# Layer-1 slot lists built from products of one-hot tables, in place of indirect stores to DRAM and a reload

## The chip, the cores and the metric

One core of one Trainium2 chip runs the whole program. The metric is the device time of one execution in microseconds, the median of the runs given; lower is better.

## The reference: what is computed

Two layers work on x of 2048 tokens (32 sequences of 64) by 512 channels. Each layer first multiplies every sequence by a 64x64 matrix chosen by an index, then adds a feed-forward network's result to x. Layer 0 is a dense network with low-rank expert additions. Layer 1, cut to what matters:

```python
x = hidden_states.reshape(-1, d)
scores = jax.nn.softmax(x @ gate_w, axis=-1)
topk_w, topk_idx = jax.lax.top_k(scores, 2)
comb = jnp.zeros((T, E)).at[jnp.arange(T)[:, None], topk_idx].add(topk_w)
g = silu(einsum('td,edh->teh', x, w_gate)) * einsum('td,edh->teh', x, w_up)
routed = einsum('teh,ehd,te->td', g, w_down, comb)
shared = silu(x @ sw_gate) * (x @ sw_up) @ sw_down
out = routed + shared
```

There are 8 experts of width 352, the shared network has width 704, and each token takes 2 experts.

## The kernel before

The program is written by hand for five engines, with counting semaphores; the order of work on each engine is the order of its code. TensorE (PE) does the products, ScalarE (ACT) the activations and roundings to float32r, VectorE (DVE) the rest on PSUM, GpSimd (POOL) the low halves and the indirect transfers, and SP the queue of plain transfers. A float32 product is made of three float32r products of high and low halves.

**The shared stage of layer 1** (about 697 to 945 us of the span) handles 4 super-tiles `s` of 512 tokens (NS = 4, J = 16 tiles of 128 tokens). For each, PE runs six gate/up blocks `q` (`gate_up_shared`, 24 matmuls each, L1489 to L1491, into banks ps_h and ps_y) and four down blocks `j` (`down_shared`, 18 matmuls each, L1504 to L1506). ACT takes the silu (L839), DVE multiplies and splits (sh_g, sh_hi, sh_lo: L1211, L1215, L1217), and after each down block adds the result to acc (L1230). PE starts gate/up block i when the product of block i-2 has been taken, and a down block when the addition two blocks earlier is done (`sy_read`). Down block 0 needs every sh_lo of its super-tile. In between, steps for the next super-tile (conditioning, transposes, router logits in bank ps_u) are woven in by `rows_step`.

**Routing** is woven into super-tile 2 (NS - 2) on DVE: after block 1 softmax and first choice, after block 2 the second choice, after block 3 `count_tokens` (PE counts with two products of a mask, then prefix sums and the table of experts by tile), after block 4 `place_tokens`, which gives every (token, choice) a slot: `pos_i` is 128 x tile + lane among 40 tiles (ETAB) of 128 lanes. The sh_g of block 5 comes after it on DVE.

**The slot lists** say for each tile and lane which token (`slot_tok`) with which weight (`slot_w`). SP fills the DRAM scratch `slot_d` with padding (L508). When `pos_ok` is set, POOL sends 32 indirect stores (L667), one for each of 16 token tiles and 2 choices, each with 128 pairs (token, weight) of 8 bytes. SP waits for them (`slot_st`) and reloads the lists as 40 rows of 128 pairs (L544, `slot_tab`). DVE turns them to float after its first addition of super-tile 3 (L1237), PE transposes them in two small matmuls between down blocks 0 and 1 (L1530), and DVE writes slot_w and slot_tok (L1241, L1242, `slot_ok`).

**The routed stage** then runs 39 slot tiles: POOL gathers the tokens of a tile (L675), PE, ACT and POOL compute the expert, and POOL scatters with addition (L686). Gathers 0 and 1 wait for `slot_ok` and the last gate/up block, gathers 2 to 4 for the last down block and stand behind other POOL work. PE takes gather 0 (L1548) after its last down block. Expert weights come on SP's queue into `e_raw` (`load_expert`, L523 to L527), which shares its memory with tiles of the shared stage. Expert 0 is loaded when those are free, its first split on DVE (L1176) stands after the first addition of super-tile 3. SP's order around it:

```python
load_expert(0)
for s in range(NS - 2):
    store_acc(s)
sp.wait_ge(slot_st, 16 * 2 * J)
sp.dma_start(slot_tab[:], slot_d...).then_inc(slot_in, 16)
for s in range(NS - 2, NS):
    store_acc(s)
for e in range(1, E):
    load_expert(e)
```

The conditioning of layer 0 (L1289) multiplies 128x128 float32 weights by 128 columns; it lies at the start of the program.

## Time and profile before

| what | value |
|---|---|
| timed runs | 1238.08, 1238.96, 1240.17 us; median 1238.96 |
| profiled execution: span, first to last instruction | 1260.6 us |
| profiled execution: a time of its own | none is given beside the span |
| busy share of the span: PE, PEld, DVE, ACT, POOL | 87%, 69%, 48%, 27%, 42% |
| mean granted TensorE clock | 0.961 |
| chain that ended last | PE 46%, DVE 18%, issue 14%, DMA 7%, POOL 5%, ACT 4%, another core or an unknown queue 4% |
| 32 indirect stores to slot_d | 31.1 us busy on POOL, 972 ns each |
| mean DMA rate | 86 GB/s |

The span is one execution taken with the hardware profiler; the timed runs are others, without it. The clock is a share of 2.4 GHz. In a timeline each row is one instruction or a merged run of them; what stands in brackets is the engine's idle time before it and what ended it. PEld rows are weight loads, which overlap PE. "issue" and an unknown queue name waits for which the profile shows no releaser.

### The profile page before, as it was taken

To read this page: it belongs to the slowest core of one execution; us is meant where nothing else is said; L and a number is where in the kernel's file an instruction comes from. 1 tells how busy PE (TensorE), PEld (TensorE's weight loads), DVE (VectorE), ACT (ScalarE), POOL (GpSimd) and SP (SyncE) were. 2 spreads that over 40 slices of the span, in tenths; PEclk is the share of its full clock that TensorE was granted. 3 is DMA by queue.
4 is the path that set the end of the run, shared out by engine and by line. 5 is a ranking of instruction groups with operands and counts; after the bars stand their busy time and mean duration, and the time that the engine had idled before them with its cause. 6 is when DMAs were issued, how large, how long until landed. Compare 5 with 4: busy or idle time off the path is not lost.

```text
span 1260.6 us, 15997 instructions
## 1 busy us (share of the span) xinstructions
PE 1092.4 (87%) x5019; PEld 866.9 (69%) x5020; DVE 610.2 (48%) x838; ACT 344.0 (27%) x638; POOL 528.2 (42%) x503
## 2 busy tenths in 40 slices
PE   7839888888898888898987999998598889998996
PEld 5627666666676666676664677777377878887895
DVE  3495665765666656756657543352143330333300
ACT  2532222122222222222222211120003434444442
POOL 3752332222322323223333400006306977888984
PEclk9959999999999999999999999999699999999998
DMA  8521211114112321022213600030106455555442
GB/s 271 195 68 37 80 35 47 63 41 163 38 45 69 111 88 43 27 81 77 84 35 113 231 34 1 34 136 1 35 17 216 82 120 141 131 137 137 77 69 39
DMA packets 52073, 108.77 MB, mean 86 GB/s; under 512 B 10296, under 2 KB 11688, under 8 KB 51016
## 3 DMA queue, kind: packets, MB, share of 16 engines
q1 hardware_dynamic: 35464, 79.82, 19.1%
q0 software_dynamic: 13408, 25.61, 10.6%
q10 hardware_dynamic: 3168, 2.90, 0.8%
q8 instruction: 20, 0.33, 0.1%
q14 instruction: 13, 0.11, 0.0%
HBM read 80.70 MB, written 27.62 MB: 86 GB/s over the span
## 4 chain that ended last, share of the span: by engine, by line
PE 46%; DVE 18%; issue 14%; DMA 7%; POOL 5%; ACT 4%; another core or an unknown queue 4%; SPq 0%; DVEq 0%; PEldq 0%; POOLq 0%; PEld 0%; ACTq 0%
DMA out_x<-yt,slot_tok 7%; DVE g_lo L1015 6%; PE ps_u L1361 5%; PE ps_y L1354 4%; DVE h L1005 3%; ACT h L798 3%; PE ps_y L1355 3%; PE ps_y L1356 3%; POOL xg L675 2%; PE ps_h L1489 2%; PE ps_h L1490 2%; PE ps_y L1491 2%; PE ps_y L1490 2%; PE ps_y L1489 2%
## 5 line engine op out<-in xcount | busy, mean ns | idle before, releaser
L579 POOL TENSOR_TENSOR w_hl<-w_raw,w_hl 128x64 fp32r<-128x64 f32 x66 | 29.8, 451 | 403.7 <-ACT w_hl L757 403.4
L1354 PE MATMUL ps_y<-w_hi,g_hi 128*128 (+1 forms) x256 | 109.9, 429 | 67.8 <-DVE g_lo L1015 67.8
L1005 DVE TENSOR_TENSOR h<-h,wb 128x512 f32<-128x512 f32 x64 | 45.3, 708 | 185.1 <-ACT h L798 185.1
L581 POOL TENSOR_TENSOR w_hl<-w_raw,w_hl 128x640 fp32r<-128x640 f32 x66 | 121.3, 1838 | 0.0
L1354 PEld LDWEIGHTS ps_y<-w_hi,g_hi 128*128 128x128 f32 x256 | 49.3, 193 | 102.4 <-issue 77.4
L798 ACT ACTIVATE h<-ps_h,bias 128x512 f32<-128x512 f32 x64 | 44.0, 687 | 215.8 <-PE ps_h L1344 215.8
L1355 PE MATMUL ps_y<-w_lo,g_hi 128*128 (+1 forms) x256 | 102.8, 401 | 0.0
L1356 PE MATMUL ps_y<-w_hi,g_lo 128*128 (+1 forms) x256 | 102.4, 400 | 0.0
L1321 PE MATMUL ps_h<-xt_hi,w_hl 128*128 128x512 f32 x256 | 101.3, 396 | 0.5 <-issue 0.5
L1322 PE MATMUL ps_h<-xt_lo,w_hl 128*128 128x512 f32 x256 | 101.2, 395 | 0.0
L1323 PE MATMUL ps_h<-xt_hi,w_hl 128*128 128x512 f32 x256 | 101.2, 395 | 0.0
L1176 DVE CAST eg_hi<-e_raw 128x2816 fp32r<-128x2816 f32 x8 | 15.3, 1914 | 161.6 <-PE ps_y L1592 149.1
L667 POOL DMA_INDIRECT slot_d<-pay,pos_i x32 | 31.1, 972 | 142.9 <-DVE pay L1166 133.5
L686 POOL DMA_INDIRECT out_x<-yt,slot_tok x39 | 74.3, 1905 | 32.2 <-DMA out_x<-yt,slot_tok 17.0
L1013 DVE TENSOR_TENSOR g_lo<-h,g_hi 128x512 fp32r<-128x512 f32 x64 | 85.7, 1340 | 0.0
L795 ACT ACTIVATE h<-ps_h,bias 128x512 f32<-128x512 f32 x64 | 43.9, 686 | 140.0 <-PE ps_h L1331 140.0
L1015 DVE TENSOR_TENSOR g_lo<-h,g_hi 128x512 fp32r<-128x512 f32 x64 | 81.6, 1274 | 0.0
L675 POOL DMA_INDIRECT xg<-xc_d,slot_tok x39 | 49.0, 1255 | 47.7 <-DVE slot_tok L1242 41.3
L1211 DVE TENSOR_TENSOR sh_g<-sh_s,ps_y 128x512 f32<-128x512 f32 x24 | 16.5, 687 | 101.6 <-ACT sh_s L839 101.5
L692 POOL TENSOR_TENSOR xg_lo<-xg_f,xg_hi 128x512 fp32r<-128x512 f32 x39 | 58.1, 1490 | 9.0 <-ACT xg_f L857 7.0
L1562 PE MATMUL ps_h<-eg_hi,xg_hi 128*128 x156 | 53.3, 342 | 5.6 <-issue 3.8
L1356 PEld LDWEIGHTS ps_y<-w_hi,g_lo 128*128 128x128 f32 x256 | 49.3, 192 | 11.9
(277 smaller groups left out, 2768.9 us busy)
## 6 DMA issues: line engine op xcount, KB each, us to landing
w_raw<-in_w1b SPq DMA_DIRECT2D x66, 353.0 KB, 3.0
e_raw<-in_wgu SPq DMA_DIRECT2D x8, 1408.0 KB
x_in<-in_x SPq DMA_DIRECT2D x4, 1024.0 KB, 7.2
xres<-in_x SPq DMA_DIRECT2D x4, 1024.0 KB, 6.8
x_d<-xres SPq DMA_DIRECT2D x4, 1024.0 KB, 4.6
acc<-x_d SPq DMA_DIRECT2D x4, 1024.0 KB, 7.8
xc_d<-xc SPq DMA_DIRECT2D x4, 1024.0 KB, 5.0
e_raw<-in_wdn SPq DMA_DIRECT2D x8, 512.0 KB
```

The costliest lines, as they stand in the source:

```text
L581: nc.gpsimd.tensor_tensor(w_hl[u][:, WT + ER:2 * WT], w_raw[u][:, 0:WT - ER], w_hl[u][:, 0:WT - ER].bitcast(F32), ALU.subtract).then_inc(w ...
L686: pool.indirect_dma_start(out=out, in_=yt[t % 2][:], in_offset=None, out_offset=bass.IndirectOffsetOnAxis(ap=slot_tok[:, t:t + 1], axis=0) ...
L798: nc.scalar.activation(h1[u][:], ps_h[:, u, :], ACT.Gelu_apprx_tanh, bias=b)\
L1005: tt(h1[u][:], h1[u][:], wb[:, v, 1, :], ALU.mult).then_inc(gch, 1)
L1013: tt(g1_lo[u][:], h1[u][:], g1_hi[u][:].bitcast(F32), ALU.subtract).then_inc(gch, 1)
L1015: tt(g_lo[u][:], h0[u][:], g_hi[u][:].bitcast(F32), ALU.subtract).then_inc(g_done, 1)
L1321: mm(ps_h[:, u, :], w_chunk(u, 0, c), xt_hi[v][:, c, :], start=(c == 0), stop=False)
L1322: mm(ps_h[:, u, :], w_chunk(u, 0, c), xt_lo[v][:, c, :], start=False, stop=False)
L1323: mm(ps_h[:, u, :], w_chunk(u, 1, c), xt_hi[v][:, c, :], start=False, stop=False)
L1354: mm(ps_y[:, j, :], g_hi[u][:, cols], sl(w2_hi), **kw)
L1355: mm(ps_y[:, j, :], g_hi[u][:, cols], sl(w2_lo), **kw)
L1356: last = mm(ps_y[:, j, :], g_lo[u][:, cols], sl(w2_hi), **kw)
```

## The change

Nothing goes to DRAM for the lists. A slot's token and weight are sums over all (token, choice) pairs of lane one-hot x (tile one-hot x value), and only one pair hits a slot, so 32 matmuls accumulate all lists in one PSUM bank (ps_u, second half): weights are the lane one-hot of a token tile (`oh_lane`, 128x128), the moving operand holds three values for each of 40 tiles (`oh_vals`, 120 columns). The values are token minus N minus lane (`carry`) and the weight's high and low halves; `slot_tok` adds the row's padding number, so empty slots get N + lane as before.

DVE makes the tables in two passes of 16 token tiles, one for each choice: `one_hots(0)` after block 5 of super-tile 2, `one_hots(1)` after the third addition of super-tile 2. PE runs `slot_sums(0)` after down block 1 of super-tile 2 and `slot_sums(1)` after gate/up block 0 of super-tile 3. DVE's `slot_lists` comes after block 1 of super-tile 3. The tables lie in memory of the shared stage's raw tiles, which e_raw covers later, so `load_expert(0)` waits for both sums (`oh_mm`).

```diff
--- before.py
+++ after.py
@@ -48,7 +48,7 @@
     xt_lo_d = scr("xt_lo_d", (NS - 2, P, DC * SUP))
     wrow_d = scr("wrow_d", (2 * J, P))
     xc_d = scr("xc_d", (N + P, D))
-    slot_d = scr("slot_d", (ETAB * P, 2), I32)
+
     x1_d = scr("x1_d", (N, D))
 
     with ExitStack() as top:
@@ -162,9 +162,15 @@
         etab_g = sb("etab_g", [P, ETAB])
         etab = sb("etab", [P, ETAB], I32)
         last_tile = sb("last_tile", [P, E + 2], I32)
-        pay = sb("pay", [P, 2, J, 2], I32)
-        slot_tab = sb("slot_tab", [ETAB, P, 2], I32)
-        slot_f = sb("slot_f", [ETAB, 2, P])
+        lane = sb("lane", [P, P])
+        pad_row = sb("pad_row", [P, 1])
+        tok_f = sb("tok_f", [P, J])
+        pos_f = sb("pos_f", [P, 2, J])
+        at_tile = sb("at_tile", [P, 2, J])
+        at_lane = sb("at_lane", [P, 2, J])
+        carry = sb("carry", [P, 2, J])
+        w1k_hi = sb("w1k_hi", [P, 2, J], F32R)
+        w1k_lo = sb("w1k_lo", [P, 2, J])
         slot_tok = sb("slot_tok", [P, ETAB], I32)
         slot_w = sb("slot_w", [P, ETAB])
 
@@ -172,6 +178,12 @@
         sb = tensors(shared)
         sg_hi = sb("sg_hi", [P, DC, 2, SH * P], F32R)
         sg_lo = sb("sg_lo", [P, DC, 2, SH * P], F32R)
+        slots = ExitStack()
+        oh = tensors(slots)
+        oh_lane = oh("oh_lane", [P, J, P], F32R)
+        oh_vals = oh("oh_vals", [P, J, 3, ETAB], F32R)
+        oh_tile = oh("oh_tile", [P, J, ETAB])
+        slots.close()
         s_raw = [sb(f"s_raw{u}", [P, 2 * SH * P]) for u in range(2)]
         xc = sb("xc", [P, TPS, D])
         xs_hi = [sb(f"xs_hi{u}", [P, DC, SUP], F32R) for u in range(2)]
@@ -504,8 +512,7 @@
             for dst in (xc_d, out):
                 for h in range(2):
                     sp.dma_start(dst[N:N + P, h * (D // 2):(h + 1) * (D // 2)], zero32).then_inc(zero_st, 16)
-            sp.wait_ge(slot_set, 3)
-            sp.dma_start(slot_d.rearrange("(t p) o -> t p o", p=P), slot_tab[:]).then_inc(slot_z_st, 16)
+
             for s in range(NS):
                 if s == 1:
                     sp.wait_ge(x1_st, 16 + 16 * NS)
@@ -531,18 +538,14 @@
             sp.wait_ge(xt1_done, DC * NS)
             sp.wait_ge(xc_st, 16 * NS)
             sp.wait_ge(xs_lo_done, DC * NS)
+            sp.wait_ge(oh_mm, 2)
             load_expert(0)
 
             def store_acc(s):
                 sp.wait_ge(sy_read, (s + 1) * TPS)
                 sp.dma_start(out[s * SUP:(s + 1) * SUP, :].rearrange("(j p) n -> p j n", p=P),
                              acc[:, s * TPS:(s + 1) * TPS, :]).then_inc(out_st, 16)
-            for s in range(NS - 2):
-                store_acc(s)
-
-            sp.wait_ge(slot_st, 16 * 2 * J)
-            sp.dma_start(slot_tab[:], slot_d.rearrange("(t p) o -> t p o", p=P)).then_inc(slot_in, 16)
-            for s in range(NS - 2, NS):
+            for s in range(NS):
                 store_acc(s)
             for e in range(1, E):
                 load_expert(e)
@@ -633,8 +636,10 @@
             through(pool, l0_over, 5)
 
 
-            nc.gpsimd.iota(slot_tab[:, :, 0], pattern=[[1, P]], base=N, channel_multiplier=0).then_inc(slot_set, 1)
-            nc.gpsimd.memset(slot_tab[:, :, 1], 0).then_inc(slot_set, 1)
+            nc.gpsimd.iota(lane[:], pattern=[[1, P]], base=0, channel_multiplier=0,
+                           allow_small_or_imprecise_dtypes=True).then_inc(slot_set, 1)
+            nc.gpsimd.iota(pad_row[:], pattern=[[1, 1]], base=N, channel_multiplier=1,
+                           allow_small_or_imprecise_dtypes=True).then_inc(slot_set, 1)
             nc.gpsimd.iota(etile[:], pattern=[[1, ETAB]], base=0, channel_multiplier=0,
                            allow_small_or_imprecise_dtypes=True).then_inc(slot_set, 1)
             for n in range(2, DC + SH // 2):
@@ -660,13 +665,6 @@
                 hi, lo, raw = shared_halves(n)
                 nc.gpsimd.tensor_tensor(lo, raw, hi.bitcast(F32), ALU.subtract).then_inc(sd_lo_done, 1)
 
-            pool.wait_ge(slot_z_st, 16)
-            pool.wait_ge(pos_ok, 1)
-            for k in range(2):
-                for j in range(J):
-                    pool.indirect_dma_start(out=slot_d, in_=pay[:, k, j, :], in_offset=None,
-                                            out_offset=bass.IndirectOffsetOnAxis(ap=pos_i[:, k, j:j + 1], axis=0))\
-                        .then_inc(slot_st, 16)
 
 
             def gather(t):
@@ -1105,9 +1103,7 @@
                     tt(mask16[:], q1["oh0"][:], q1["oh1"][:], ALU.add).then_inc(mask_ok, 1)
 
             def count_tokens():
-                for k in range(2):
-                    nc.vector.tensor_copy(pay[:, k, :, 0], tok_id[:])
-
+                nc.vector.tensor_scalar(tok_f[:], tok_id[:], float(N), None, ALU.subtract)
                 dve.wait_ge(cnt_done, 1)
                 tot = ps_u[:, 0, P:2 * P].rearrange("p (j e) -> p j e", e=E)
                 link(nc.vector.tensor_copy(rank[:], ps_u[:, 0, 0:P].rearrange("p (j e) -> p j e", e=E)))
@@ -1158,12 +1154,42 @@
                 link(tt(ca[:], ca[:], tot, ALU.subtract))
                 link(tt(ca[:], ca[:], rank[:], ALU.add))
                 link(tt(ca[:], ca[:], xb_[:].unsqueeze(1).to_broadcast([P, J, E]), ALU.add))
+                nc.vector.tensor_copy(w1k_hi[:], w1k[:])
                 for k, oh in ((0, oh0), (1, oh1)):
                     link(tt(rank[:], ca[:], oh, ALU.mult))
-                    last = nc.vector.tensor_reduce(c1["m" if k else "s"][:], rank[:], AX.X, ALU.add)
-                    link(last)
-                    link(nc.vector.tensor_copy(pos_i[:, k, :], c1["m" if k else "s"][:]))
-                nc.vector.tensor_copy(pay[:, :, :, 1].bitcast(F32), w1k[:]).then_inc(pos_ok, 1)
+                    link(nc.vector.tensor_reduce(pos_f[:, k, :], rank[:], AX.X, ALU.add))
+                link(nc.vector.tensor_copy(pos_i[:], pos_f[:]))
+                link(nc.vector.tensor_single_scalar(pos_i[:], pos_i[:], 7, ALU.logical_shift_right))
+                link(nc.vector.tensor_copy(at_tile[:], pos_i[:]))
+                link(nc.vector.scalar_tensor_tensor(out=at_lane[:], in0=at_tile[:], scalar=-float(P), in1=pos_f[:],
+                                                    op0=ALU.mult, op1=ALU.add))
+                tt(w1k_lo[:], w1k[:], w1k_hi[:].bitcast(F32), ALU.subtract)
+                link(tt(carry[:], tok_f[:].unsqueeze(1).to_broadcast([P, 2, J]), at_lane[:], ALU.subtract))
+
+            def one_hots(k):
+
+                if k == 0:
+                    dve.wait_ge(sd_lo_done, SH // 2)
+                    dve.wait_ge(xc_st, 16 * NS)
+                    dve.wait_ge(xt1_done, DC * NS)
+                else:
+                    dve.wait_ge(oh_mm, 1)
+                def over(col, n):
+                    return col[:, k, :].unsqueeze(2).to_broadcast([P, J, n])
+
+                link(tt(oh_tile[:], etile[:].unsqueeze(1).to_broadcast([P, J, ETAB]), over(at_tile, ETAB),
+                        ALU.is_equal))
+                tt(oh_lane[:], lane[:].unsqueeze(1).to_broadcast([P, J, P]), over(at_lane, P), ALU.is_equal)\
+                    .then_inc(oh_ok, 1)
+                for n, val in enumerate((carry[:], w1k_hi[:].bitcast(F32), w1k_lo[:])):
+                    tt(oh_vals[:, :, n, :], oh_tile[:], over(val, ETAB), ALU.mult).then_inc(oh_ok, 1)
+
+            def slot_lists():
+
+                dve.wait_ge(oh_mm, 2)
+                nc.vector.tensor_scalar(slot_tok[:], ps_u[:, 1, 0:ETAB], pad_row[:, 0:1], None, ALU.add)
+                link(nc.vector.tensor_copy(slot_w[:], ps_u[:, 1, ETAB:2 * ETAB]))
+                tt(slot_w[:], ps_u[:, 1, 2 * ETAB:3 * ETAB], slot_w[:], ALU.add).then_inc(slot_ok, 1)
 
 
             def split_expert(e, u, k):
@@ -1224,22 +1250,18 @@
                         counts = count_tokens()
                     if (s, q) == (NS - 2, ROUTE_AT + 3):
                         place_tokens(*counts)
+                    if (s, q) == (NS - 2, ROUTE_AT + 4):
+                        one_hots(0)
+                    if (s, q) == (NS - 1, 1):
+                        slot_lists()
                 for j in range(TPS):
                     dve.wait_ge(sy_done, s * TPS + j + 1)
                     a = acc[:, s * TPS + j, :]
                     tt(a, ps_y[:, 2 + j % 2, :], a, ALU.add).then_inc(sy_read, 1)
                     if rows_step_after_down(s, j):
                         rows_step(*rows_step_after_down(s, j))
-                    if (s, j) == (NS - 1, 0):
-                        dve.wait_ge(slot_in, 16)
-                        for k in range(2):
-                            src = slot_tab[:, :, k]
-                            last = nc.vector.tensor_copy(slot_f[:, k, :], src.bitcast(F32) if k else src)
-                        last.then_inc(slot_cv, 1)
-                    if (s, j) == (NS - 1, 1):
-                        dve.wait_ge(slot_tr, 1)
-                        nc.vector.tensor_copy(slot_w[:], ps_u[:, 1, ETAB:2 * ETAB])
-                        nc.vector.tensor_copy(slot_tok[:], ps_u[:, 1, 0:ETAB]).then_inc(slot_ok, 1)
+                    if (s, j) == (NS - 2, 2):
+                        one_hots(1)
                     if s == NS - 1:
                         if j == 0:
                             dve.wait_ge(e_in, 48)
@@ -1506,6 +1528,14 @@
                     last = mm(o, sh_lo[:, q, cols], sd_hi[:, q, :], start=False, stop=(q == SH - 1))
                 last.then_inc(sy_done, 1)
 
+            def slot_sums(k):
+
+                pe.wait_ge(oh_ok, 4 * (k + 1))
+                for j in range(J):
+                    last = mm(ps_u[:, 1, 0:3 * ETAB], oh_lane[:, j, :], oh_vals[:, j].rearrange("p k t -> p (k t)"),
+                              start=(k == 0 and j == 0), stop=(k == 1 and j == J - 1))
+                last.then_inc(oh_mm, 1)
+
             for k in range(ROWS_STEPS):
                 rows_step(0, k)
                 keep_warm(ps_h[:, 0, :], 2)
@@ -1520,16 +1550,14 @@
                         mask_row = mask16[:].rearrange("p j e -> p (j e)")
                         mm(ps_u[:, 0, 0:P], tri[:], mask_row, start=True, stop=True)
                         mm(ps_u[:, 0, P:2 * P], ones16[:], mask_row, start=True, stop=True).then_inc(cnt_done, 1)
+                    if (s, q) == (NS - 1, 0):
+                        slot_sums(1)
                 for j in range(TPS):
                     down_shared(s, j)
                     if rows_step_after_down(s, j):
                         rows_step(*rows_step_after_down(s, j))
-                    if (s, j) == (NS - 1, 0):
-                        pe.wait_ge(slot_cv, 1)
-                        for k in range(2):
-                            last = nc.tensor.transpose(ps_u[:, 1, k * ETAB:(k + 1) * ETAB], slot_f[:, k, :],
-                                                       ident[0:ETAB, 0:ETAB])
-                        last.then_inc(slot_tr, 1)
+                    if (s, j) == (NS - 2, 1):
+                        slot_sums(0)
 
 
             pe.wait_ge(etab_ok, 1)
```

Line numbers of the changed program differ (L1526 to L1528 there are L1504 to L1506 here, L1237 to L1243 are L1211 to L1217, L1260 is L1230).

DVE, from the sh_g of block 5 of super-tile 2 on. Before:

```order
L1166 COPY pay<-w1k 128x32 [waits rch]
L1211 TENSOR_TENSOR sh_g<-sh_s,ps_y 128x512 [waits slo_done,sil_done]
L1215 CAST sh_hi<-sh_g 128x512 [waits sy_done,mul_done]
L1217 TENSOR_TENSOR sh_lo<-sh_g,sh_hi 128x512 [waits shi_done]
L1230 TENSOR_TENSOR acc<-ps_y,acc 128x512 [waits sy_done] x4
```

In the changed program, with the end of placing:

```order
L1161 CAST pos_i<-pos_f 128x32 [waits rch]
L1162 TENSOR_SCALAR pos_i<-pos_i 128x32 [waits rch]
L1163 CAST at_tile<-pos_i 128x32 [waits rch]
L1164 SCALAR_TENSOR_TENSOR at_lane<-at_tile,pos_f 128x32 [waits rch]
L1166 TENSOR_TENSOR w1k_lo<-w1k,w1k_hi 128x32 [waits rch]
L1167 TENSOR_TENSOR carry<-tok_f,at_lane 128x32
L1237 TENSOR_TENSOR sh_g<-sh_s,ps_y 128x512 [waits slo_done,sil_done,rch]
L1241 CAST sh_hi<-sh_g 128x512 [waits sy_done,mul_done]
L1243 TENSOR_TENSOR sh_lo<-sh_g,sh_hi 128x512 [waits shi_done]
L1180 TENSOR_TENSOR oh_tile<-etile,at_tile 128x640 [waits xt1_done,xc_st,sd_lo_done]
L1182 TENSOR_TENSOR oh_lane<-lane,at_lane 128x2048 [waits rch]
L1185 TENSOR_TENSOR oh_vals<-oh_tile,carry 128x16x40
```

More operations stand before the sh_g, and five large ones (three writes of oh_vals) between the sh_lo and the additions.

PE, from the end of down block 1 of super-tile 2, in the changed program:

```order
L1526 MATMUL ps_y<-sd_hi,sh_hi 128x512
L1527 MATMUL ps_y<-sd_lo,sh_hi 128x512
L1528 MATMUL ps_y<-sd_hi,sh_lo 128x512
L1535 MATMUL ps_u<-oh_vals,oh_lane 128x120 [waits oh_ok]
L1535 MATMUL ps_u<-oh_vals,oh_lane 128x120 x15
L1526 MATMUL ps_y<-sd_hi,sh_hi 128x512 [waits sy_read]
```

Sixteen products stand between down blocks 1 and 2, which followed each other directly; the same sixteen rows come again after gate/up block 0 of super-tile 3.

SP, the loads and stores around expert 0. Before:

```order
L523 DMA e_raw<-in_wgu 128x4x704 [waits xc_st,xs_lo_done,xt1_done,sd_lo_done]
L525 DMA e_raw<-in_wdn 128x2x512
L527 DMA e_raw<-in_wdn 96x512
L538 DMA out_x<-acc 128x4x512 [waits sy_read] x2
L544 DMA slot_tab<-slot_d 40x256 [waits slot_st]
L538 DMA out_x<-acc 128x4x512 [waits sy_read] x2
```

In the changed program:

```order
L530 DMA e_raw<-in_wgu 128x4x704 [waits xs_lo_done,xc_st,oh_mm,xt1_done,sd_lo_done]
L532 DMA e_raw<-in_wdn 128x2x512
L534 DMA e_raw<-in_wdn 96x512
L546 DMA out_x<-acc 128x4x512 [waits sy_read] x4
L530 DMA e_raw<-in_wgu 128x4x704 [waits e_done]
```

The reload is gone, and the first load, with all stores behind it, waits for the products.

## Rows read from the trace of the kernel before

**Rows 1.** The page's first line: span and instructions.
```profile
span 1260.6 us, 15997 instructions
```

**Rows 2.** Windows of the shared stage: us, busy us (xcount) of each engine, PEclk, DMA share, GB/s.
```profile
871.00:879.00 8.00, 8.00 (x37) 6.61 (x36) 0.69 (x1) 0.00 (x0) 6.17 (x7) 1.00 0.02 1
879.00:898.00 19.00, 6.95 (x13) 2.85 (x11) 0.00 (x0) 0.00 (x0) 14.06 (x15) 0.61 0.02 1
```

**Rows 3.** Timeline of PE, last super-tile: start us, us, line, shapes [idle before <-releaser].
```profile
878.78 0.39 PE L1491 MATMUL ps_h<-xs_hi,sg_lo 128*128 128x512 f32 x1
879.37 0.40 PE L1489 MATMUL ps_y<-xs_hi,sg_hi 128*128 128x512 f32 x1 [0.20 <-issue]
...
896.87 0.58 PE L1491 MATMUL ps_y<-xs_hi,sg_lo 128*128 128x512 f32 x1 [1.51 <-issue]
903.29 0.80 PE L1489 MATMUL ps_h<-xs_hi,sg_hi 128*128 128x512 f32 x1 [5.84 <-DVE sh_g L1211]
...
907.17 0.40 PE L1489 MATMUL ps_h<-xs_hi,sg_hi 128*128 128x512 f32 x1
```

**Rows 4.** Timelines of ACT and of DVE in the same stretch.
```profile
901.92 0.60 ACT L839 ACTIVATE sh_s<-ps_h 128x512 f32<-128x512 f32 x1 [48.09 <-remote]
...
873.77 0.69 DVE L1230 TENSOR_TENSOR acc<-ps_y,acc 128x512 f32<-128x512 f32 x1 [6.11 <-remote]
```

**Rows 5.** Timeline of POOL: the first and the last of the 32 indirect stores.
```profile
856.79 1.12 POOL L667 DMA_INDIRECT slot_d<-pay,pos_i  x1 [133.49 <-DVE pay L1166]
...
896.37 0.97 POOL L667 DMA_INDIRECT slot_d<-pay,pos_i  x1 [0.30 <-issue]
```

**Rows 6.** DMA queues in 862:865, in 832:835 and in 879:903: packets, MB, share of 16 engines.
```profile
q8 instruction: 1, 0.02, 5.8%
...
q8 instruction: 1, 0.02, 1.9%
...
q1 hardware_dynamic: 438, 0.84, 11.1%
q0 software_dynamic: 483, 0.02, 1.6%
```

**Rows 7.** Timeline of PE between the first two down blocks of the last super-tile.
```profile
930.75 0.39 PE L1506 MATMUL ps_y<-sd_hi,sh_lo 128*128 128x512 f32 x1
932.19 0.31 PE L1530 MATMUL ps_u<-ident,slot_f 40*128 40x40 f32 x2 [1.05 <-DVE slot_f L1237]
932.43 0.50 PE L1504 MATMUL ps_y<-sd_hi,sh_hi 128*128 128x512 f32 x1
```

**Rows 8.** Timeline of DVE: two operations of placing, and the last sh_lo of super-tile 2.
```profile
854.67 0.17 DVE L1165 CAST pos_i<-c_s 128x16 int32<-128x16 f32 x1
...
855.73 0.18 DVE L1166 COPY pay<-w1k 128x32 f32<-128x32 f32 x1
...
857.00 0.69 DVE L1217 TENSOR_TENSOR sh_lo<-sh_g,sh_hi 128x512 fp32r<-128x512 f32 x1
```

**Rows 9.** Timeline of PE, super-tile 2: last products of down block 0, start of block 2.
```profile
857.75 0.50 PE L1504 MATMUL ps_y<-sd_hi,sh_hi 128*128 128x512 f32 x1 [1.22 <-DVE sh_lo L1217]
...
862.69 0.39 PE L1504 MATMUL ps_y<-sd_hi,sh_hi 128*128 128x512 f32 x1
```

**Rows 10.** Timeline of DVE: tensor_tensor of 320, 2816 and 1024 elements.
```profile
847.98 0.49 DVE L1136 TENSOR_TENSOR etab<-etile,ex_b 128x320 f32<-128x320 f32 x1
...
933.70 3.09 DVE L1179 TENSOR_TENSOR eg_lo<-e_raw,eg_hi 128x2816 fp32r<-128x2816 f32 x1
...
941.53 1.22 DVE L1185 TENSOR_TENSOR ed_lo<-e_raw,ed_hi 128x1024 fp32r<-128x1024 f32 x1
```

**Rows 11.** Timeline of PE, conditioning of layer 0.
```profile
26.97 3.73 PE L1289 MATMUL ps_y<-bd,x_in 128*128 128x128 f32 x32
```

**Rows 12.** Expert 1: its load on SP's queue, and its first use on DVE.
```profile
946.14 0.51 SPq L523 DMA_DIRECT2D e_raw<-in_wgu  x1
...
958.20 2.61 DVE L1176 CAST eg_hi<-e_raw 128x2816 fp32r<-128x2816 f32 x1 [12.50 <-DMA e_raw<-in_wdn]
```

More of the change, by code:

```diff
@@ L287, in adaln_ffn @@
         cnt_done = sem("cnt_done")
-        pos_ok = sem("pos_ok")
         etab_ok = sem("etab_ok")
         slot_set = sem("slot_set")
-        slot_z_st = sem("slot_z_st")
         zero_st = sem("zero_st")
-        slot_st = sem("slot_st")
-        slot_in = sem("slot_in")
-        slot_cv = sem("slot_cv")
-        slot_tr = sem("slot_tr")
+        oh_ok = sem("oh_ok")
+        oh_mm = sem("oh_mm")
         slot_ok = sem("slot_ok")
```

## The prediction

> **What bounds the kernel now.** I read the page first and set its span, 1260.6 us [rows 1], against the timed runs: median 1238.96 us, 1238.08 to 1240.17. The span runs from the first instruction to the last and is already 21.6 us longer than the median, so the profiled execution holds at least that much that the timed ones don't. Every price below comes from it; they are applied to the median only after asking what the surplus is.
>
> The chain of waits names TensorE in the shared stage of layer 1, and one piece, 48 us put down to an unknown queue, that fits no work. The windows show it [rows 2]: from 871 to 879 us PE is busy throughout at full clock, from 879 to 898 it has 13 matmuls at a mean granted clock of 0.61, that is between its two levels of 1.2 and 2.4 GHz after so little work. One by one [rows 3]: matmuls that follow each other every 0.227 us come 1 to 3.5 us apart from 879, and the row at 903.29 opens the third gate/up block of the last super-tile. The first block begins at 870.85 and a block is 24 matmuls, 24 x 0.227 = 5.44 us, so it was due at 870.85 + 2 x 5.44 = 881.73: 21.56 us late. The next nine intervals last until 907.17, 3.88 us where 9 x 0.227 = 2.04 are normal, 1.84 us for the clock. **The hole is 23.4 us.** ScalarE and VectorE are held as well [rows 4]: the silu at 901.92 had its input at about 876.7, and the addition at 873.77 started some 3 us after its matmuls.
>
> The hole lies inside the 32 indirect stores, 1.27 us apart from 856.79 to 897.3 [rows 5]. Is it their price? The transfers say it isn't starvation of data [rows 6]: between 879 and 903 us the software queue fills 1.6% of the DMA engines' time, and no instruction packet is under way. The last such packet for PE started between 862 and 865, took 5.8% of 16 x 3 us = 2.8 us against 0.9 us for the one before (1.9%), and had landed long before the hole.
>
> So take the hole out: 1260.6 - 23.4 = 1237.2 us, and the timed median is 1.8 us above that, room for what lies around a span. **I read the hole as belonging to the profiled execution, not to the timed ones**: if all of it were in the timed runs, 21.6 us of slowdown would have to lie elsewhere in the profile, and I see no such place. I infer this from two numbers, the trace doesn't show it; the first two rivals are what follows if it is wrong.
>
> **The change part by part**, on the timeline without the hole, where PE's order of work is the path.
>
> *Stores, reload, two transposes out.* The 40.5 us of POOL lie beside PE's work. Without the hole gate/up ends near 903.5 and the first down block near 907.6, while the stores end at 897.3 and the reload some 4 us later. POOL has nothing else to do, so the stores' going gives nothing. On PE the two transposes stand between down blocks [rows 7]: 930.75 to 932.43 is 1.68 us where 0.23 is normal. **-1.45 us**. The gathers 0 and 1 can start earlier, but PE takes their rows only after the last down block, which it reaches now without a gap; gather 2 stays behind other POOL work. Nothing gained there.
>
> *Counting and placing, before the last block's products.* VectorE runs without a gap to the write of sh_lo at 857.00, and PE's row at 857.75 waits 1.22 us for it [rows 8, 9]: anything added here is on the path. Removed: a copy of pay, two casts at 0.21 us (to the next start), one copy at 0.10. Added: a cast, a shift, a cast and a multiply-add on 128x32 in a linked chain, 4 x 0.21; two unlinked 0.10; the linked carry 0.20. That is 1.24 in, 0.42 + 0.10 + 0.07 out: **+0.65 us**.
>
> *One-hots 0.* VectorE's tensor_tensor costs 0.49 us at 320 elements, 1.22 at 1024, 3.09 at 2816 [rows 10], 1.04 ns for each further element. So 640 elements take 0.82 and 2048 take 2.29. The next start after sh_lo is 857.61 + 0.65 = 858.26; oh_tile until 859.11, oh_lane 2.21 more, three values at 0.74, the last write at 863.62. PE would be ready for the products at 862.69 + 0.65 = 863.34: **+0.45 us** with the restart after a wait. Queued behind the one-hots are the additions of down blocks 0 and 1; PE asks for the first only after the products, so nobody else waits.
>
> *One-hots 1* start after the third addition (about 870.6), end near 876 and delay only the fourth addition. Their products come after a gate/up block that ends at 879.3: no wait. The list pass (three 40-element operations) fits in VectorE's 3.5 us gaps.
>
> *Products, 2 x 16 matmuls of 128x128 weights by 120 columns.* No row has this shape. Nearest is the layer-0 conditioning, 32 records of 128x128 by 128 columns in 3.73 us [rows 11]: 0.117 us each, if one record is enough. The float32r rows that take one record all have at least 352 columns; the 128-column rows are float32 and take two records. If a short float32r matmul goes at the float32 rate, it is 0.233. So 1.87 or 3.73 us for each group; I take 1.87, because float32r is single-record in every row there is, and keep 3.73 for the range. With 0.1 us of switching per group: **+3.9 us**. The Trainium skill (TensorE: Matmul & The Clock Gate, Back-to-back issue gap) gives about 81 ns as the sustained spacing at 128 columns; by that page the two groups would cost 2.6 + 0.2 and the whole sum 1.1 us less.
>
> *Expert 0's load* waits for the second products (new), so it moves from 819 to about 881 us, and the stores of super-tiles 0 and 1 move behind it on SP's queue. Expert 1's load took 12 us from issue to use [rows 12]. Expert 0 is used after the first addition of the last super-tile, near 913 on this timeline: 20 us to spare. Free; were that cover gone, each us late would be a us on the path.
>
> *Smaller.* POOL's two iotas replace two instructions before a wait of over 4 us: nothing. SP loses a 0.42 us issue nobody waits for: nothing.
>
> Sum: -1.45 + 0.65 + 0.45 + 3.9 = +3.55 us. The profiled span would be 1260.6 - 23.4 + 3.5 = 1240.7; **the timed median 1238.96 + 3.55, about 1242.5 us**. At the high matmul price it is + 7.3: 1246.3.
>
> **The rivals.**
> (1) *The hole is real.* 128 tiny writes every 1.27 us hold PE, ACT and DVE in timed runs too. For: it starts and ends with them, three engines are held at once. Against: span minus median. Price: 1238.96 - 23.4 + 3.5 = 1219.1 us, faster. It decides once more than 3.5 us of the hole is in the timed runs. 10%.
> (2) *A part of it is real.* For: the fetch that took 2.8 us instead of 0.9, and the addition about 3 us late, both before the hole. With a third of the hole, 7.8 us (an estimate: all from 0 to 21.6 is open if the profile is long elsewhere), the time is 1238.96 - 7.8 + 3.5 = 1234.7 us. 10%. The Trainium skill (Runtime: NRT & Kernel Launch) has a profile's total some 6.2 us above the reported time in every kernel; were this so of the span, 6.2 + 1.8 = 8.0 us of the hole would be real and the time 1234.5. No row here shows such an offset.
> (3) *The additions are cheaper and drown in the noise.* Transposes of 128 columns in the routed stage follow at near 0.09 us; at that price the products are 2.9 us, and without restarts the sum is about +2.1: 1241.1 us, within 0.2%. 25%.
>
> **How the numbers follow.** Forecast +3.5 to +7.3 us: 55%, likeliest 1242.5, its own range 1241 to 1247. 0.2% of this time is 2.5 us, about what a measurement can tell from no change: faster is below 1236.5 (rivals 1 and 2, 20%), same 25%, slower above 1241.4, 55%. The range 1234.5 to 1247 leaves out rival 1 and the tails.
>
> **What would show it.** Right: a span near 1241, less than 4 us from the median; no stretch with PEclk under 1.0 between 857 and 927; products 0 in about 2 us (or 3.7), after a wait under 1 us; the e_raw copy with no wait on its load. Wrong: a timed median under 1237, which says that the hole was in the timed runs; or a hole still there without the stores.

## The result and the profile after

The changed kernel took 1246.32 us, the median of four runs (1243.11 to 1246.83), beside 1239.45 us of the kernel before in the same session: ratio 1.0054, 95% interval 1.0036 to 1.0073. Eleven further runs of the unaltered kernel gave 1243.17 us (1241.36 to 1246.55) beside 1239.72 us (34 runs, 1237.01 to 1243.15): ratio 1.0034, interval 1.0021 to 1.0047. So it is slower: by 6.9 us in the first four runs, by 3.5 us in the longer series, whose interval is 2.6 to 5.8 us. The forecast was 1242.5 us in a range of 1234.5 to 1247.0, "slower" at 55%.

The page of the changed kernel, its first line and the granted clock in 40 slices:

```profile
span 1241.3 us, 16035 instructions
...
PEclk9969999999999999999999899999999999989998
```

The span was forecast at 1240.7. This profiled run took 1243.11 us, 1.8 above its span. The windows of the stage in which the profile before had its hole [rows 2] (columns as there):

```profile
857.00:871.00 14.00, 12.09 (x55) 10.03 (x55) 8.34 (x11) 0.00 (x0) 0.00 (x0) 0.88 0.01 2
871.00:879.00 8.00, 8.00 (x37) 6.64 (x36) 6.52 (x7) 0.00 (x0) 0.00 (x0) 1.00 0.00 0
879.00:898.00 19.00, 19.00 (x94) 16.00 (x93) 5.89 (x12) 1.79 (x3) 0.00 (x0) 1.00 0.75 270
898.00:930.00 32.00, 31.02 (x142) 25.58 (x140) 15.38 (x19) 2.87 (x5) 3.70 (x4) 1.00 0.13 45
```

PE is busy throughout from 871 to 898. But the first window has a granted clock of 0.88, which the forecast did not have. PE's timeline there (start us, us, line, shapes, [idle before <-releaser]), to be read beside [rows 9] of the kernel before:

```profile
856.68 0.39 PE L1528 MATMUL ps_y<-sd_hi,sh_lo 128*128 128x512 f32 x1
858.98 0.53 PE L1526 MATMUL ps_y<-sd_hi,sh_hi 128*128 128x512 f32 x1 [1.91 <-DVE sh_lo L1243]
859.31 0.62 PE L1527 MATMUL ps_y<-sd_lo,sh_hi 128*128 128x512 f32 x1
859.73 0.63 PE L1528 MATMUL ps_y<-sd_hi,sh_lo 128*128 128x512 f32 x1
...
862.29 0.60 PE L1528 MATMUL ps_y<-sd_hi,sh_lo 128*128 128x512 f32 x1
862.72 0.40 PE L1526 MATMUL ps_y<-sd_hi,sh_hi 128*128 128x512 f32 x1
862.95 0.39 PE L1527 MATMUL ps_y<-sd_lo,sh_hi 128*128 128x512 f32 x1
...
865.26 0.39 PE L1528 MATMUL ps_y<-sd_hi,sh_lo 128*128 128x512 f32 x1
865.49 1.90 PE L1535 MATMUL ps_u<-oh_vals,oh_lane 128*128 128x120 f32 x16
867.22 0.45 PE L1526 MATMUL ps_y<-sd_hi,sh_hi 128*128 128x512 f32 x1
```

The wait for sh_lo is 1.91 us instead of 1.22. Behind it the matmuls come every 0.42 to 0.43 us from the second on, the lower of the clock's two levels (1.2 GHz; the granted clock from 859.3 to 862.7 is 0.50), until 862.72, and then every 0.23 (2.4 GHz). The sixteen products start right behind down block 1, with no wait, and take 1.73 us from the first start to the next matmul's, 0.108 each. VectorE's tables:

```profile
858.23 0.69 DVE L1243 TENSOR_TENSOR sh_lo<-sh_g,sh_hi 128x512 fp32r<-128x512 f32 x1
858.84 0.82 DVE L1180 TENSOR_TENSOR oh_tile<-etile,at_tile 128x640 f32<-128x640 f32 x1
859.69 2.29 DVE L1182 TENSOR_TENSOR oh_lane<-lane,at_lane 128x2048 fp32r<-128x2048 f32 x1
861.90 0.82 DVE L1185 TENSOR_TENSOR oh_vals<-oh_tile,carry 128x640 fp32r<-128x640 f32 x1
...
863.37 0.82 DVE L1185 TENSOR_TENSOR oh_vals<-oh_tile,w1k_lo 128x640 fp32r<-128x640 f32 x1
```

0.82 and 2.29 us are what the forecast had interpolated from [rows 10]. Last, PE's waits from 850 to 960 us (in total, times, longest), of the changed kernel:

```profile
PE ps_y L1526 <- DVE sh_lo L1243: 1.9, 1, 1.9
PE ps_h L1590 <- ACT xg_hi L852: 1.8, 2, 0.9
PE ps_y L1620 <- POOL rgt_lo L702: 1.7, 1, 1.7
PE ps_u L1576 <- DMA xg<-xc_d,slot_tok: 0.4, 1, 0.4
```

and of the kernel before, in the second profile taken of it:

```profile
PE ps_y L1592 <- POOL rgt_lo L704: 3.1, 2, 2.3
PE ps_u L1548 <- DMA xg<-xc_d,slot_tok: 1.9, 1, 1.9
PE ps_h L1562 <- ACT xg_hi L854: 1.8, 2, 0.9
PE ps_y L1504 <- DVE sh_lo L1217: 1.2, 1, 1.2
PE ps_u L1530 <- DVE slot_f L1237: 1.0, 1, 1.0
```

Gone is the wait for slot_f. The wait for a gather, 1.9 us, has become 0.4: a gain that the forecast had excluded. The wait for rgt_lo is 1.7 once in place of 3.1 in two; it lies behind the third turn of x, and no run follows it up.

### The profile page after: what moved, and what is told of

It reads as the page before. It is cut to its first block, busy times and chain, and to the rows that moved or that the text cites. A ratio compares the mean times of both kernels' runs of the same rounds, so it can differ in the third digit from the quotient of the medians.

```text
span 1241.3 us, 16035 instructions
## 1 busy us (share of the span) xinstructions
PE 1095.9 (88%) x5049; PEld 875.2 (71%) x5050; DVE 626.1 (50%) x850; ACT 344.2 (28%) x638; POOL 496.9 (40%) x471
## 4 chain that ended last, share of the span: by engine, by line
PE 51%; DVE 19%; issue 14%; POOL 6%; ACT 4%; DMA 4%; SPq 0%; DVEq 0%; PEldq 0%; POOLq 0%; PEld 0%; ACTq 0%
DVE g_lo L1013 6%; PE ps_u L1383 5%; PE ps_y L1376 4%; DMA out_x<-yt,slot_tok 4%; DVE h L1003 3%; ACT h L796 3%; PE ps_y L1377 3%; PE ps_y L1378 3%; PE ps_y L1526 2%; PE ps_y L1528 2%; PE ps_y L1527 2%; POOL xg L673 2%; PE ps_h L1511 2%; PE ps_y L1511 2%; PE ps_y L1513 2%
## 5 line engine op out<-in xcount | busy, mean ns | idle before, releaser
L1202 DVE CAST eg_hi<-e_raw 128x2816 fp32r<-128x2816 f32 x8 | 17.8, 2224 | 155.9 <-PE ps_y L1620 144.7
L1237 DVE TENSOR_TENSOR sh_g<-sh_s,ps_y 128x512 f32<-128x512 f32 x24 | 16.5, 688 | 80.5 <-ACT sh_s L837 80.5
L702 POOL TENSOR_TENSOR rgt_lo<-rgt_f,rgt_hi 128x384 fp32r<-128x384 f32 x39 | 52.0, 1334 | 12.1 <-ACT rgt_f L873 12.1
```

## The experiments

Runs of one and the same kernel differ by 6 us: the 34 runs of the kernel before go from 1237.01 to 1243.15. The profiles show two places. Ahead of the changed stretch: the first product of the token counts starts anywhere between 839.6 and 842.9 us. And behind it, in the routed stage, where the granted clock varies from execution to execution (1000 to 1100 us: 0.91 in one profile of these kernels, 0.97 in another). The stretch that the change touches repeats much better, to 0.01 us up to the first turn of x and to 0.07 us up to the third. So beside the timed ratio I read two distances on PE's timeline, both from the first product of the token counts (ps_u<-mask,tri): to the first turn of x (L1548 before, L1576 after), and to the third, which waits for gather 2. A "turn" is the transposing of one gathered tile on PE. In the second profile of the kernel before these are the rows

```profile
842.31 0.23 PE L1521 MATMUL ps_u<-mask,tri 128*128 128x128 bf16 x1 [0.38 <-DVE mask L1105]
...
921.82 0.60 PE L1548 MATMUL ps_u<-ident,xg 128*128 128x128 f32 x4
...
935.84 0.66 PE L1548 MATMUL ps_u<-ident,xg 128*128 128x128 f32 x4 [1.89 <-DMA xg<-xc_d,slot_tok]
```

and so 921.82 - 842.31 = 79.51 and 935.84 - 842.31 = 93.53 us. In the first profile of the changed kernel they are

```profile
842.42 0.23 PE L1551 MATMUL ps_u<-mask,tri 128*128 128x128 bf16 x1 [0.37 <-DVE mask L1103]
...
926.28 0.60 PE L1576 MATMUL ps_u<-ident,xg 128*128 128x128 f32 x4
...
938.78 0.44 PE L1576 MATMUL ps_u<-ident,xg 128*128 128x128 f32 x2 [0.36 <-DMA xg<-xc_d,slot_tok]
```

and the distances 83.86 and 96.36 us. All results (each ratio is to the kernel before, timed in the same session; in the expectations (2,5) is gate/up block 5 of super-tile 2):

| kernel | first turn | third turn | wait there | timed median us (runs) | ratio to before, 95% |
|---|---|---|---|---|---|
| before, first profile less 23.4 | 79.52 | 93.58 | 1.91 | | |
| before_again | 79.51 | 93.53 | 1.89 | 1239.76 (12) | 0.9991 to 1.0017 |
| before_longer_place | 81.67 | 95.48 | 1.59 | 1242.12 (12) | 1.0002 to 1.0034 |
| before_late_place | 78.11 | 91.99 | 1.82 | 1240.41 (12) | 0.9986 to 1.0015 |
| before_late_gathers | 77.98 | 89.91 | none | 1235.16 (12) | 0.9951 to 0.9978 |
| changed, first profile | 83.86 | 96.36 | 0.36 | 1246.32 (4) | 1.0036 to 1.0073 |
| after_again | 83.86 | 96.29 | 0.30 | 1243.17 (11) | 1.0021 to 1.0047 |
| after_warm | 82.66 | 95.22 | 0.43 | 1240.71 (12) | 1.0000 to 1.0022 |
| after_with_stores | 83.87 | 96.62 | 0.69 | 1244.12 (8) | 1.0025 to 1.0056 |
| after_extra_products | 87.44 | 100.00 | 0.49 | 1246.35 (6) | 1.0034 to 1.0073 |
| after_late_place | 80.65 | 93.18 | 0.39 | 1238.46 (12) | 0.9984 to 1.0012 |
| after_late_gathers | 81.46 | 93.43 | none | 1239.95 (12) | 0.9995 to 1.0018 |
| after_early_turn | (moved) | 91.98 | none | 1237.67 (12) | 0.9978 to 1.0001 |
| after_early_turn_2 | (moved) | 91.18 | none | 1237.46 (12) | 0.9963 to 0.9990 |

**The changed kernel again** (no edit).

> The changed kernel again, unaltered, for more timed runs and a second profile. Of its four runs so far one took 1243.1 us and three 1246.3 to 1246.8. Theory A (the sum of the terms is what the change costs, and the rest is scatter of single runs): new runs lie between 1243 and 1247, a profile differs from the first one in small waits all over the routed stage. Theory B (a stall of some 3 us that comes and goes at one place of the changed part): a profile of a run near 1246.5 shows it in one piece, at the clock's fall at 859 to 863 us or at the late expert load.

The distances are those of the first profile to 0.07 us, and the runs fill 1241.4 to 1246.6, five of the eleven below the 1243 of theory A. No stall of 3 us shows in the changed stretch. But the run that was profiled took 1241.66 us, not one near 1246.5, so that the first three long runs were scatter is the likely reading and not shown.

**The kernel before again** (no edit).

> The kernel before again, unaltered. The 23.4 us hole at 879 to 903 us stood in its first profile and not in the profile of the same kernel with a later placing. Theory A (an event of that one execution): the profile has a span near 1237, no stretch of PEclk under 0.95 between 871 and 903, and from the count products to the first turn of x it takes 102.9 - 23.4 = 79.5 us. Theory B (it belongs to this kernel whenever it is profiled): the hole is there again, span about 1261, timed runs near 1239.

Theory A for the distance, to a hundredth of a us: 79.51. The window that had 13 matmuls at a clock of 0.61 [rows 2] now is

```profile
879.00:898.00 19.00, 19.00 (x85) 15.73 (x84) 6.14 (x10) 1.79 (x3) 14.63 (x15) 1.00 0.03 2
```

with the stores running on POOL as before (14.63 us, x15). The span is 1241.5, not 1237, but its run was the second longest of twelve (1243.15 us). The hole was an event of one execution, not even of profiling as such: none of the other thirteen profiles has it.

**A longer placing in the kernel before.**

```diff
+for _ in range(3):
+    link(nc.vector.tensor_copy(pos_i[:, 1, :], c1["m"][:]))
```

> The kernel before with three linked 16-element casts more in the placing, 3 x 0.21 us, so that TensorE's wait for sh_lo of (2,5) grows from 1.22 to about 1.87 us, as in the changed kernel, and nothing else is added. If the length of the wait makes the clock fall: matmuls of 0.43 us for nine rows behind it, and from the count products to the first turn of x 79.5 + 0.65 + 1.8 = 82.0 us. Rival (the clock falls for something else in the changed kernel, VectorE's tables or the missing stores): no row of 0.43 us, 80.2 us.

The clock falls, with nothing of the new code there:

```profile
856.46 0.69 PE L1506 MATMUL ps_y<-sd_hi,sh_hi 128*128 128x512 f32 x1 [1.81 <-DVE sh_lo L1219]
856.95 0.63 PE L1507 MATMUL ps_y<-sd_lo,sh_hi 128*128 128x512 f32 x1
857.38 0.63 PE L1508 MATMUL ps_y<-sd_hi,sh_lo 128*128 128x512 f32 x1
...
859.94 0.44 PE L1508 MATMUL ps_y<-sd_hi,sh_lo 128*128 128x512 f32 x1
860.21 0.39 PE L1506 MATMUL ps_y<-sd_hi,sh_hi 128*128 128x512 f32 x1
```

The way to the first turn grows by 2.16 us (82.0 was expected, 81.67 came): 0.62 us of wait and some 1.5 us of clock. The 1.2 us waits in the same place left the clock alone in both profiles of the kernel before.

So in this place the longer wait brings the fall. The length of a wait alone does not decide it, though. In the second profile of the kernel before, the wait for gather 2 is as long, 1.89 us, and the matmuls behind it come every 0.22 to 0.23 us, with a granted clock of 1.00 from 936.0 to 938.4 us:

```profile
936.57 0.39 PE L1588 MATMUL ps_y<-ed_lo,rgt_hi 128*128 x1
936.79 0.39 PE L1587 MATMUL ps_y<-ed_hi,rgt_hi 128*128 x1
937.02 0.40 PE L1588 MATMUL ps_y<-ed_lo,rgt_hi 128*128 x1
```

Waits of 1.91, 1.82 and 1.59 us for gather 2 in three other profiles kept the clock in the same way. What tells the two places apart, the runs leave open.

**Matmuls on zeros in the wait of the changed kernel.**

```diff
+if (s, j, q) == (NS - 2, 0, SH - 1):
+    keep_warm(ps_h[:, 0, :], 8)
 if j == 0:
     pe.wait_ge(slo_done, s * SH + q + 1)
```

> The changed kernel with eight matmuls on zeros (8 x 0.216 us) put into TensorE's 1.9 us wait for sh_lo of (2,5). It keeps the wait and takes away only what the idle does to the clock. If the fall of the clock costs: the nine matmuls of 0.43 us behind the wait go back to 0.22, 1.2 to 1.9 us below the changed kernel as far as the wait for the one-hot tables does not take it up (first products at 865.5, tables complete at 864.2, so at most 1.3 us). Rival (the clock falls whatever TensorE did just before, or what it wins is waited for at the products): within 0.3 us.

The wait for sh_lo stays, filled (seven of the eight have records); the fall goes:

```profile
855.72 1.67 PE L1296 MATMUL ps_h<-zero 128*128 128x512 bf16 x7
857.53 0.50 PE L1528 MATMUL ps_y<-sd_hi,sh_hi 128*128 128x512 f32 x1
857.87 0.40 PE L1529 MATMUL ps_y<-sd_lo,sh_hi 128*128 128x512 f32 x1
...
862.79 2.00 PE L1537 MATMUL ps_u<-oh_vals,oh_lane 128*128 128x120 f32 x16 [0.21 <-DVE oh_vals L1185]
```

The nine intervals behind the wait take 2.17 us in place of 3.74, and a wait for the tables appears that the slow clock had covered. Net 83.86 - 82.66 = 1.20 us, the lower end of what was expected. Timed it is 2.5 us less than the changed kernel; the 1.3 us beyond the distance are within what such medians scatter.

**The late placing**, in the changed kernel

```diff
-    if (s, q) == (NS - 2, ROUTE_AT + 3):
+    if (s, q) == (NS - 2, ROUTE_AT + 4):
         place_tokens(*counts)
-    if (s, q) == (NS - 2, ROUTE_AT + 4):
-        one_hots(0)
...
+    if (s, j) == (NS - 2, 0):
+        one_hots(0)
...
-    if (s, j) == (NS - 2, 1):
+    if (s, j) == (NS - 2, 2):
         slot_sums(0)
```

> The placing behind the last of the six shared blocks (2,5) in place of in front of it, the first one-hot tables behind the first add of super-tile 2, the first sixteen products behind its down block 2. If the extra over my sum is TensorE's 1.9 us wait for sh_lo of (2,5) and the fall of its clock behind it (9 matmuls at 0.43 us), both go: no wait for L1243 at 858 us, no row of 0.43 us there, and the time is 2.5 to 4 us below that of the changed kernel (1242 to 1244 if that stands at 1246.3). Rival (wait and fall are made up for by the wait for the one-hot tables or by the slack of VectorE): within 1 us of the changed kernel.

and, its first two lines alone, in the kernel before.

> The kernel before with the placing alone moved behind the last shared block. It had a 1.22 us wait there and no fall of the clock. Theory (every such wait counts in full): 1.0 to 1.3 us below the kernel before, 1237.7 to 1238.5. Rival (the stores, issued 3 us later, are late for the reload, or the wait was hidden): no change, 1239.4. Profile: if the 23 us stall among the 32 stores belongs to profiled executions only, it is there again in the profile, the profile's own run is about 1262, and the timed runs are near 1238.

Both distances fall: by 3.21 us in the changed kernel (wait and clock), as foreseen, and by 1.40 us in the kernel before, a little more than its wait of 1.2 us. Timed, the changed kernel gains 4.7 us, more than its range of 2.5 to 4, and equals the kernel before. The kernel before shows no timed gain (1240.41 us, where 1237.7 to 1238.5 was expected): its 1.4 us drown in an interval of ±0.15%. Nor did its profile have the hole that was expected in it. The two differ by 80.65 - 78.11 = 2.54 us: that is what two groups of products, with their wait of 0.36 us for the tables, cost more than two transposes.

**Two groups of products more.**

```diff
 if (s, q) == (NS - 1, 0):
+    pe.wait_ge(oh_ok, 8)
+    for _ in range(2):
+        for j in range(J):
+            mm(ps_u[:, 0, 0:3 * ETAB], oh_lane[:, j, :],
+               oh_vals[:, j].rearrange("p k t -> p (k t)"), start=(j == 0), stop=(j == J - 1))
     slot_sums(1)
```

> The changed kernel with 32 products more of the same shape, two groups of 16, ahead of the second group, into the other half of that PSUM pair; their sums are not used. If each group costs what the rows show (17 intervals of 0.108 us less the one that any instruction takes, 1.73 us), the way from the count products to the first turn of x grows from 83.9 to 87.3 us and the time by 3.4 to 3.5 us. Rival (groups of small products hide behind slack later, as the gathers or the expert's load are waited for anyway): less than 1.5 us.

87.44 - 83.86 = 3.58 us for two groups, 1.79 each, and the third turn moves by as much: each group costs in full.

**The stores back in the changed kernel**, into a table that nobody reads (POOL makes payload and positions itself; the reload is not put back). The main part of the edit:

```diff
+pool.wait_ge(pos_ok, 1)
...
+for k in range(2):
+    for j in range(J):
+        pool.indirect_dma_start(out=slot_d, in_=pay[:, k, j, :], in_offset=None,
+                                out_offset=bass.IndirectOffsetOnAxis(ap=pos_s[:, k, j:j + 1], axis=0))\
+            .then_inc(slot_st, 16)
```

> The changed kernel with the 32 indirect stores put back on POOL, into a scratch table that nobody reads. Theory A (the stores cost nothing beside PE's work, but their traffic on the software queue or on POOL makes gather 2 land late): time within 0.5 us of the changed kernel up to the first turn of x (83.9 us from the count products), and PE's wait for gather 2 is again 1.8 us in place of 0.3 to 0.4, so +1.5 us in all. Theory B (the earlier gather has another cause): that wait stays at 0.4 and the time is that of the changed kernel, 1243. Theory C (such stores can hold the engines): a hole of many us shows in the profile or in some timed runs.

The 32 stores cost 0.01 us to the first turn, and no hole. The wait for gather 2 becomes 0.69, not 1.8: theory B mostly, and the cause of the shorter gather stays open. It is not the time of issue: POOL issues gather 2 at 930.90 us in the second profile of the kernel before and at 935.37 in the first of the changed one, 9.1 us after the first turn in both. One thing goes with the wait in all ten profiles with this order of the gathers: the four of kernels of the old kind have one instruction packet on the DMA engines between 8 and 12 us after the first turn, and a wait of 1.6 to 1.9 us; the six of the new kind have no such packet there, and 0.3 to 0.7. From 931.82 to 933.82 us of the second profile of the kernel before:

```profile
q1 hardware_dynamic: 226, 0.40, 54.7%
q0 software_dynamic: 69, 0.24, 40.6%
q8 instruction: 1, 0.02, 3.9%
```

If that is the cause, the gain is one of where the code happens to lie. I did not move the code alone.

**A better place for each.** Gathers 2 and 3 right behind the last shared down block, in all three kernels

```diff
 x_low(0)
-products(0)
-x_low(1)
 pool.wait_ge(sy_done, NS * TPS)
-for t in range(2, 5):
-    gather(t)
+gather(2)
+gather(3)
+products(0)
+x_low(1)
+gather(4)
```

with the late placing; the changed kernel also with slot_sums(0) behind down block 3, and in one version with

```diff
 for j in range(TPS):
+    if (s, j) == (NS - 1, TPS - 1):
+        turn_x(0, 0, 16, first=True)
     down_shared(s, j)
```

> The changed kernel with the late placing, the first products behind the last down block of super-tile 2, gathers 2 and 3 issued right after the last shared down block instead of behind the second x low half, and the first turn of x ahead of the last shared down block, which only the early slot lists allow (gather 0 starts at 905 us there, at 915 in the kernel before). Against the late placing alone: the wait for the products' tables (0.35 us), the 0.9 us wait for the first x high half and the 0.4 us wait for gather 2 go, and the first wait of 2.9 us for the low half of g shrinks by up to 2.6 us: 1.6 to 4.2 us less, a timed median of 1234.3 to 1237. Rival (what is won there is waited for at the later scatters): within 0.5 us of the late placing, 1238.5.

> The same without the early turn of x. It should lie 0.9 us above the version with it and 0.7 to 3.3 us below the late placing alone, 1235.2 to 1237.8. The gathers share the DMA engines with a 1 MB store and an expert's load that start at the same time: if they land before that load is under way, no wait for gather 2; if not, the wait stays at 0.3 to 1 us.

> The kernel before with the late placing and the same order of the gathers, as the fair opponent: these two edits do not need the slot lists from products. From the count products to the first turn of x 78.1 us as with the late placing alone, the 1.8 us wait for gather 2 gone, the first wait for the low half of g shorter by up to 2.6 us: 1235 to 1237.5. If it equals the changed kernel with the early turn, the change itself buys nothing even when it is well placed.

The kernel before with its two edits reached 1235.16 us, 0.9965 (0.9951 to 0.9978), the fastest in this study: gathers 2 and 3 are issued in POOL's idle time, and gather 2 is no longer waited for.

```profile
921.80 1.29 POOL L692 TENSOR_TENSOR xg_lo<-xg_f,xg_hi 128x512 fp32r<-128x512 f32 x1 [5.56 <-ACT xg_f L858]
923.24 0.97 POOL L675 DMA_INDIRECT xg<-xc_d,slot_tok  x1 [0.15 <-issue]
924.52 0.96 POOL L675 DMA_INDIRECT xg<-xc_d,slot_tok  x1 [0.30 <-issue]
926.54 0.93 POOL L700 TENSOR_TENSOR rg<-rs,ru 128x352 f32<-128x352 f32 x1 [1.06 <-ACT ru L869]
```

The changed kernel missed both of its ranges. Without the early turn it took 1239.95 us (1235.2 to 1237.8 expected) and got slower to the first turn (81.46 after 80.65), since down block 3, now ahead of the products, waits 1.0 us for an addition that stands behind the one-hot tables on VectorE. With the early turn it took 1237.67 us (1234.3 to 1237 expected), with the same wait. My own edit had made that wait, so one run put the products back behind block 2:

```diff
-    if (s, j) == (NS - 2, 3):
+    if (s, j) == (NS - 2, 2):
         slot_sums(0)
```

> The version with the early turn of x, and the first products back behind down block 2 of super-tile 2. Behind down block 3 they had left that block to wait 1.0 us for an add that VectorE's tables hold up; behind block 2 there was a wait of 0.35 us instead. Theory: the 1.0 us wait goes, 0.35 comes back, count products to first turn 77.4 - 0.65 = 76.7 us, to the third turn 91.3 us, and the time about 0.7 us below the version before it, 1236.5 to 1237.2: still above the kernel before with its two edits, which reaches the third turn after 89.9 us and took 1235.2. Rival: the timed runs come out at or below 1235.2, and the change pays once placed well.

91.18 us to the third turn, 91.3 expected; timed 1237.46, ratio 0.9976 (0.9963 to 0.9990), just above the 1236.5 to 1237.2 expected. With all its edits it beats the kernel before. It is not shown to beat that kernel with its two edits, which reaches the third turn 1.27 us sooner without products; the timed intervals of the two overlap.

## Why the prediction held, step by step

The time and the direction came as forecast, in part by luck: two terms that the sum did not have cancelled each other. One of the signs that the prediction named did not come either: it wanted no stretch with a clock under 1.0 between 857 and 927 us, and there is one of 0.88.

- **The hole belongs to the one execution: right**, shown by the second profile (79.51 against 102.92 - 23.4 = 79.52). The first two rivals fall with it. In every run whose span is on record the time lies 1.6 to 2.0 us above the span, so there is no larger offset in which a part of the hole could hide.
- **The stores cost nothing: right.** Put back in the changed kernel, they cost 0.01 us up to the first turn.
- **The transposes, -1.45 us: right**, by subtraction. Two groups of products at 1.79 and the 0.36 us wait of the late placing are 3.94; the late placing with products is only 2.54 above that without, which leaves 1.40 for the transposes.
- **Placing, +0.65 us: right in size** (1.22 to 1.91, +0.69), **and its consequence was missed.** Behind 1.9 us of idle PE's clock went to its lower level: the nine intervals from 858.98 to 862.72 take 3.74 us where they take 2.2 at the full clock, so +1.5 us. The step "anything added here is on the path" priced the wait and not what follows it.
- **One-hot wait, +0.45 us: did not come**, because the slow clock covered it; with a warm clock it is 0.21 us.
- **Products, 2 x (1.87 + 0.1) = +3.9 us: right in kind, 0.3 too high**: 3.58, that is 0.108 us for each matmul instead of 0.117. The float32r records count once, as taken. The Trainium skill (TensorE: Matmul & The Clock Gate, Back-to-back issue gap) has about 81 ns at 128 columns; these of 120 columns follow at 108 ns, and the measurement decides.
- **Expert 0's load is free: right.** Its copy on VectorE had no wait for it.
- **"Nothing gained there" of the gathers: wrong.** I dismissed gather 2 because it stays behind other POOL work. It does, and is issued no sooner, but PE waits 1.9 us for it before and 0.3 to 0.4 after: -1.5 us, for a reason that no run shows.

To the first turn this makes -1.4 + 0.7 + 1.5 + 3.6 = +4.4 (measured 83.86 - 79.51 = +4.35), to the third +2.8 (96.33 - 93.53). Forecast +3.55, timed +3.5 (11 runs beside 34; the first four alone gave +6.9). So the total was right by more than its terms deserve: two missed terms of 1.5 us each, one on either side, cancelled. Without the second, which has no known cause, the distance to the third turn would have grown by 4.4 us. The third rival, within 0.2%, is excluded by both intervals (from 1.0021 and from 1.0036 on), and its price for the products, 2.9 us, was too low.

## What to carry over

A profile of one execution may hold an event of 20 us that no timed run has: compare its own time with the timed ones before pricing anything in it. When work is put in front of something that TensorE waits for, price the wait and what the idle can do to the clock behind it, and look in the trace of the new kernel whether it did. Better, move such work behind the awaited result first, which here was worth 3.2 us of distance and 4.7 us timed. And give the old kernel the same good placing before crediting the new one: here the old way of storing, well placed, came out no slower, with its third turn 1.27 us sooner and overlapping timed intervals.

## What was not expected of the hardware

- TensorE kept its full clock over waits of 1.19 and 1.22 us and lost it behind waits of 1.81 to 1.91 us in the same place, in five profiles of five with the longer wait left empty, for 3.4 to 3.8 us; matmuls on zeros in the wait kept the clock. In one of the five (with the stores back) the first three matmuls behind the wait still ran at the full clock. The length of the wait does not decide alone: waits of 1.59 to 1.91 us for gather 2, in four profiles, kept the clock. What decides, no run tells.
- The 23.4 us in which PE, ACT and DVE nearly stood still came in one execution and in none of the thirteen other profiles. Its cause is open.
- PE waited 1.6 to 1.9 us for gather 2 where an instruction packet ran beside it and 0.3 to 0.7 where none did; seen together, not shown to be cause and effect.
